# A graph network on one core: operand splits of the dense stages in three pieces, first products by source block, edge weights prepared on GpSimd

## The edit

- The input of a stage is split in three pieces (blocks 0 to 7, 8 to 19, 20 to 24) in place of two halves. In stages 0 to 2 the casts and subtractions for the next stage are placed among the work on the last groups of the stage (`tail`), and a layer norm of a group stands apart from its projection (`norm_group`). Ahead of stages 4 and 5 all pieces are split once the instance norm is done; ahead of stage 0 the layer norm goes piece by piece.
- The products of the first two target groups go by source block: piece 0 for both groups, then piece 1, then piece 2. The other groups are as before.
- The 25 sums for the out-degrees stand at other places: 11 in stage 0, 8 in stage 1 (four ahead of its first group's sum), 6 in stage 2 (four ahead of the first). The degrees are finished at iteration 4 of stage 2, not 6.
- The zeros in the weights of the edge layers, the split of their bias and the copy of `X1` go from VectorE to GpSimd, where they stand after the last scatter and before the first `cast_sources`. TensorE starts the edge layers on two summed groups of rows rather than four; ScalarE takes its first two attribute copies earlier.

The diff, cut to its core (the split of `BE2` on GpSimd is five operations in a row, of which the first is shown):

```diff
@@
 PW = 3 * D + 2
-HALF = (NB + 1) // 2
-HALVES = (slice(0, HALF), slice(HALF, NB))
+PARTS = (slice(0, 8), slice(8, 20), slice(20, NB))
+AT_BEGIN = ((0, 0), (0, 1), (1, 0), (0, 2), (1, 1), (1, 2), (2, 0), (2, 1), (2, 2))
+AT_TAIL = ((0, 0), (0, 1), (0, 2), (1, 0), (1, 1), (1, 2), (2, 0), (2, 1), (2, 2))
+ALL_DONE = ((0, 0), (1, 0), (0, 1), (0, 2), (1, 1), (2, 0), (1, 2), (2, 1), (2, 2))
+SPLITS = (AT_BEGIN,) + (AT_TAIL,) * 3 + (ALL_DONE,) * 2
 CHUNKS = ((0, 8), (8, 16), (16, NB))
-COUNTED = 6
+COUNTED = 4
+OUT_SUMS = {(0, 0): 3, (0, 1): 2, (0, 2): 2, (0, 3): 2, (0, 4): 2, (1, 0): 4, (1, 1): 1, (1, 2): 1, (1, 3): 1, (1, 4): 1,
+    (2, 0): 4, (2, 1): 1, (2, 2): 1}
 EARLY = 16
@@
+def source_at(i, piece, k):
+    return 9 * i + SPLITS[i].index((piece, k)) + 1
+def cast_at(i, piece, k):
+    return 6 * i + [e for e in SPLITS[i] if e[1] < 2].index((piece, k)) + 1
 def loads_by(q):
@@
                         in_=staged[:, k % 2, j, :], in_offset=None).then_inc(slotted[k % 2], 16)
+            prepare_weights()
             bucket_edges()
@@
             rounds(pool, gathers, s == 0)
+    def prepare_weights():
+        for j in range(2):
+            pool.wait_ge(slotted[j], 16 * STAGED * (CHUNKED // 2))
+        pool.wait_ge(adj_free, 1)
+        nc.gpsimd.memset(W1[0:D, :, 1, :], 0.0).then_inc(hidden_weights_ready, 1)
...
+        nc.gpsimd.memset(W1[D:P, :, 0, :], 0.0).then_inc(hidden_weights_ready, 1)
...
+        for r in range(4):
+            rows_of = slice(ED * r, ED * (r + 1))
+            nc.gpsimd.memset(W1Z[rows_of, :, r // 2, 1 - r % 2, :], 0.0).then_inc(edge_weights_ready, 1)
...
+            nc.gpsimd.memset(W1Z[rows_of, :, 1 - r // 2, :, :], 0.0).then_inc(edge_weights_ready, 1)
...
+        for r in range(2):
+            nc.gpsimd.memset(WE2[D * r:D * (r + 1), :, 1 - r, :], 0.0).then_inc(edge_weights_ready, 1)
...
+        nc.gpsimd.memset(BE2s[:, :, :], 0.0).then_inc(edge_weights_ready, 1)
...
+        pool.wait_ge(late, 16 * len(narrow_weights))
+        nc.gpsimd.tensor_copy(BE2p[:, 0, :, :], BE2[:, :, :]).then_inc(edge_weights_ready, 1)
...
+        for r in range(3):
+            nc.gpsimd.tensor_copy(BE2s[32 * r:32 * r + 1, :, :], BE2p[32 * r:32 * r + 1, r, :, :])\
...
+        pool.wait_ge(rows_in, len(CHUNKS))
+        nc.gpsimd.tensor_copy(X1[:, :, :], normed).then_inc(first_rows_kept, 1)
@@
         high_rows(3)
+        keep_attr(0)
         mid_rows(2)
+        keep_attr(1)
         mid_rows(3)
         for s in range(-6, ALL_STEPS + 10):
-            if s % 2 == 0 and s // 2 + 3 < PAIRED:
+            if s % 2 == 0 and 2 <= s // 2 + 3 < PAIRED:
                 keep_attr(s // 2 + 3)
@@
-        splits = [0]
-        def split(scaled):
...
+        def cast_part(i, piece, k):
+            b = PARTS[piece]
+            act.wait_ge(rest_in, source_at(i, piece, k))
+            of = cat[:, b, D:2 * D] if i >= 3 or k else cat[:, b, 0:D]
+            nc.scalar.activation(parts[:, b, k * D:(k + 1) * D], of, ACT.Copy)\
+              .then_inc(parts_ready if k == 2 else cast, 1)
+        def root_group(g):
+            root(stat[:, 1, 0:dims(g)[1] + (QUAD if g == NQ - 1 else 0)], eps5)
+        root(stat[:, 1, 0:8], eps5)
+        cast_part(0, 0, 0)
+        root(stat[:, 1, 0:12], eps5)
+        for piece, k in AT_BEGIN[1:5]:
+            cast_part(0, piece, k)
+        root(stat[:, 1, 0:5], eps5)
+        for piece, k in AT_BEGIN[5:]:
+            cast_part(0, piece, k)
         for s in range(DENSE):
-            for it in range(1, NQ + 2):
+            for it in range(1, NQ - 1):
                 if s == 2 and it == COUNTED:
                     root(stat[:, 6, :], zero)
-                if it <= NQ:
-                    copy_cat(s, it - 1)
-                if s in (1, 2) and it >= 2 and it != NQ:
-                    root(stat[:, 1, 0:dims(it - 2)[1] + (QUAD if it > NQ else 0)], eps5)
+                copy_cat(s, it - 1)
+                if s in (1, 2) and it >= 2:
+                    root_group(it - 2)
+            copy_cat(s, NQ - 2)
             if s >= 3:
+                copy_cat(s, NQ - 1)
                 root(part[:, 4:5], eps3)
-            if s < DENSE - 1:
-                split(s >= 2)
+                if s < DENSE - 1:
+                    for piece, k in ALL_DONE:
+                        cast_part(s + 1, piece, k)
+                continue
+            cast_part(s + 1, 0, 0)
+            copy_cat(s, NQ - 1)
+            cast_part(s + 1, 0, 1)
+            if s > 0:
+                root_group(NQ - 3)
+            cast_part(s + 1, 0, 2)
+            for k in range(3):
+                cast_part(s + 1, 1, k)
+            if s > 0:
+                root_group(NQ - 1)
+            for k in range(3):
+                cast_part(s + 1, 2, k)
@@
-            for g in range(NQ + 2):
-                if g < NQ:
-                    b0, n = dims(g)
-                    wait(pe, nb_taken, s * NQ + max(0, g - 1))
-                    for b in range(n):
-                        lo = (b0 + b) * P
-                        m = min(P, ACOLS - lo)
+            def product(g, b, c):
+                lo = (g * QUAD + b) * P
+                m = min(P, ACOLS - lo)
+                at = g % 2 * 2 * BANK + b * (BANK // 2)
+                return nc.tensor.matmul(agg_ps[0:m, at:at + PW], adj[:, c, lo:lo + m], parts[:, c, :],
+                                        start=c == 0 and (b % 2 == 0 or g >= 2), stop=c == NB - 1,
+                                        skip_group_check=g < 2)
+            def first_groups():
+                wait(pe, nb_taken, s * NQ)
+                for i, blocks in enumerate(PARTS[:-1]):
+                    pe.wait_ge(parts_ready, s * len(PARTS) + (i + 1))
+                    for c in range(blocks.start, blocks.stop):
+                        for g in range(2):
+                            for b in range(QUAD):
+                                product(g, b, c)
+                pe.wait_ge(parts_ready, s * len(PARTS) + len(PARTS))
+                for g in range(2):
+                    for c in range(PARTS[-1].start, NB):
+                        for b in range(QUAD):
+                            last = product(g, b, c)
+                    last.then_inc(nb_ready, 1)
+            first_groups()
+            for g in range(1, NQ + 2):
+                if 2 <= g < NQ:
+                    wait(pe, nb_taken, s * NQ + (g - 1))
+                    for b in range(dims(g)[1]):
                         for c in range(NB):
-                            if g == 0 and b == 0 and c in (0, HALF):
-                                pe.wait_ge(parts_ready, s * 2 + (1 if c == 0 else 2))
-                            at = g % 2 * 2 * BANK + b * (BANK // 2)
-                            last = nc.tensor.matmul(agg_ps[0:m, at:at + PW], adj[:, c, lo:lo + m],
-                                                    parts[:, c, :], start=c == 0, stop=c == NB - 1)
+                            last = product(g, b, c)
                     last.then_inc(nb_ready, 1)
@@
             if l == 0:
-                pe.wait_ge(hidden_weights_ready, 1)
+                pe.wait_ge(hidden_weights_ready, 2 if wide == 1 else 1)
+                if wide == 1:
+                    pe.wait_ge(late, 16 * len(narrow_weights))
             for u in range(UNITS):
@@
                     pe.wait_ge(attr_back[q % RING], loads_by(q))
+            if n == 0:
+                pe.wait_ge(edge_weights_ready, 19)
             wait(pe, y_done, n - 1)
@@
                 pe.wait_ge(dst_in[q % RING], loads_by(q))
+            if n == 0:
+                pe.wait_ge(h_summed, 4)
             pe.wait_ge(low_done, n + 1)
@@
-        pe.wait_ge(edge_weights_ready, 1)
-        pe.wait_ge(h_summed, 4)
+        pe.wait_ge(h_summed, 2)
         for s in range(-6, ALL_STEPS + 2):
@@
                 link(V.tensor_copy(BE2s[32 * r:32 * r + 1, :, :], BE2p[32 * r:32 * r + 1, r, :, :]))
-        def unit_weights():
...
@@
-        splits = [0]
-        def split(scaled):
...
+        def split_part(i, piece, k):
+            b = PARTS[piece]
+            scaled = i >= 3
+            if k == 0 and scaled:
+                V.tensor_tensor(neighbours[:, b, :], own[:, b, :], per_node(dinv[:, b]), ALU.mult)\
+                 .then_inc(rest_in, 1)
+            elif k == 0:
+                wait(v, rest_in, source_at(i, piece, 0) - 1)
+                v.sem_inc(rest_in, 1)
+            else:
+                of = own if k == 1 and not scaled else neighbours
+                v.wait_ge(rest_in, source_at(i, piece, k - 1))
+                v.wait_ge(cast, cast_at(i, piece, k - 1))
+                V.tensor_tensor(neighbours[:, b, :], of[:, b, :], parts[:, b, (k - 1) * D:k * D], ALU.subtract)\
+                 .then_inc(rest_in, 1)
...
             v.wait_ge(slots_empty, 16 * FILLS)
-            norm(own, X[:, :, :], neighbours, True)
-            split(False)
+            for piece, b in enumerate(PARTS):
```

(100 more changed lines are left out.)

## The program it belongs to

```python
h = relu(layernorm(x))
x = x + sage(sage(h))            # stages 0, 1: h @ Ws + mean_of_neighbours(h) @ Wn + b
h = relu(layernorm(x))
x = x + relu(mean(h) @ Wl + h @ Wr + b)          # stage 2
h = relu(layernorm(x))
for i in range(3):                               # stages 3, 4, 5, self loops left out
    T = segment_sum(w[:, None] * h[row], col)    # w = -dinv[row] * dinv[col], dinv from out-degrees
    h = instance_norm(h @ W0[i].T + T @ W1[i].T + b[i])   # mean and variance over all nodes
x = x + relu((h_last + h_first) / 2)
h = relu(layernorm(x))
for l in range(5):                               # the edge layers
    hh = leaky(h @ W1[l] + b1[l]) @ W2[l] + b2[l]
    e = leaky(edge_attr @ We1[l] + be1[l]) @ We2[l] + be2[l]
    h = layernorm(h + segment_sum(hh[src] * e * dot_scale[l], dst) * res_w[l])
x = x + h
```

## Where the time went without the edit

| | before |
|---|---|
| time, median of 3 | 2345.05 us (2337.07 to 2346.7) |
| profiled execution: time, span | 2338.44 us, 2336.6 us |
| PE / PEld busy | 1971.2 (84%) / 1639.4 (70%) us |
| VectorE (DVE) busy | 1826.7 us (78%) |
| GpSimd (POOL) busy | 1573.8 us (67%) |
| ScalarE (ACT) busy | 1149.0 us (49%) |
| dense products (L1212) | x3750, 336.9 us busy, from 277.0 to 751.8 us |
| sums of `outs` (L1893) | 3.44 us each, 25 of them |
| cast of one half (L1122) | 872 ns median, x36 |

### Its profile

How to read it: one execution, slowest core, us unless ns; L and a number is a source line. 1 busy time by engine, 2 the same in 40 slices (tenths; PEclk the granted TensorE clock), 3 DMA queues, 4 the chain that set the end, 5 groups by cost and what they waited for, 6 DMA issues and landing times.

```text
span 2336.6 us, 62436 instructions
## 1 busy us (share of the span) xinstructions
PE 1971.2 (84%) x23587; PEld 1639.4 (70%) x23588; DVE 1826.7 (78%) x3056; ACT 1149.0 (49%) x1992; POOL 1573.8 (67%) x1444
## 2 busy tenths in 40 slices
PE   2466589659779388888879999999999999999996
PEld 0234489659769266766768888888887887888885
DVE  8888896682442679878878988898888978898886
ACT  3577401111110277777765555555555555555553
POOL 1577777227773057777656777777777777777776
PEclk9998799879889699999999999999999999999998
DMA  6121121002110123333324343333433333333332
GB/s 242 23 27 25 24 29 27 11 3 30 23 27 12 48 94 112 117 116 109 102 93 140 116 130 112 122 118 123 128 114 119 118 128 116 117 123 123 123 123 57
DMA packets 229870, 207.10 MB, mean 89 GB/s; under 512 B 135939, under 2 KB 144387, under 8 KB 228587
## 3 DMA queue, kind: packets, MB, share of 16 engines
q1 hardware_dynamic: 216299, 196.33, 28.3%
q0 software_dynamic: 13312, 7.27, 1.4%
HBM read 151.39 MB, written 52.13 MB: 87 GB/s over the span
## 4 chain that ended last, share of the span: by engine, by line
PE 35%; POOL 34%; DVE 14%; ACT 9%; issue 7%; DMA 1%; POOLq 1%; DVEq 0%; SPq 0%; ACTq 0%
POOL adj L771 15%; POOL adj L776 15%; PE agg_ps L1212 12%; ACT adj L955 7%; PE e_ps L1419 5%; PE agg_ps L1440 4%; PE agg_ps L1460 3%; PE z_ps L1408 3%; POOL adj L784 2%; PE agg_ps L1194 2%; DVE X L1815 2%; DVE outs L1893 1%; PE agg_ps L1185 1%; PE agg_ps L1187 1%; PE e_ps L1228 1%
## 5 line engine op out<-in xcount | busy, mean ns | idle before, releaser
L776 POOL TENSOR_TENSOR adj<-adj 128x512 bf16<-128x512 f32 x410 | 506.1, 1234 | 322.3 <-ACT adj L955 322.3
L742 POOL DMA_INDIRECT slots<-staged,slot_at x416 | 435.3, 1046 | 193.0 <-issue 130.2
L771 POOL TENSOR_TENSOR adj<-adj 128x512 f32<-128x512 f32 x410 | 529.8, 1292 | 8.5 <-ACT adj L950 8.1
L955 ACT ACTIVATE adj<-adj 128x512 bf16<-128x512 f32 x410 | 258.8, 631 | 517.5 <-POOL adj L771 515.6
L1419 PE MATMUL e_ps<-adj 128*128 128x128 f32 x3280 | 448.7, 280 | 6.3 <-DVE adj L2072 3.4
L1419 PEld LDWEIGHTS e_ps<-adj 128*128 128x128 f32 x3280 | 407.3, 193 | 36.1 <-issue 30.7
L2086 DVE SCALAR_TENSOR_TENSOR adj<-adj 128x512 f32<-128x512 f32 x410 | 394.2, 961 | 4.5 <-ACT adj L944 4.5
L1212 PE MATMUL agg_ps<-parts,adj 128*128 128x194 bf16 (+1 forms) x3750 | 336.9, 252 | 67.2 <-ACT parts L1122 67.2
L1212 PEld LDWEIGHTS agg_ps<-parts,adj 128*128 128x128 bf16 (+1 forms) x3750 | 329.9, 101 | 70.0 <-ACT parts L1122 68.1
L1460 PEld LDWEIGHTS agg_ps<-adj 128*128 128x128 fp8e4 x3280 | 260.1, 98 | 168.5 <-issue 157.6
L1440 PE MATMUL agg_ps<-adj 128*128 128x64 bf16 x9840 | 377.3, 193 | 0.0
(11 more groups left out here) (291 smaller groups left out, 2259.6 us busy)
## 6 DMA issues: line engine op xcount, KB each, us to landing
adj<-turned_attr SPq DMA_DIRECT2D x164, 256.0 KB, 3.0
adj<-hot_sources SPq DMA_DIRECT2D x164, 256.0 KB, 3.7
adj<-hot_targets_in SPq DMA_DIRECT2D x164, 256.0 KB, 2.7
slots<-cat SPq DMA_DIRECT2D x8, 1394.0 KB, 18.0
adj<-slots SPq DMA_DIRECT2D x41, 272.0 KB, 3.5
turned_attr<-adj SPq DMA_DIRECT2D x41, 256.0 KB, 3.5
hot_sources<-adj SPq DMA_DIRECT2D x41, 256.0 KB, 2.0
hot_targets_in<-adj SPq DMA_DIRECT2D x41, 256.0 KB, 2.5
```

What stands on the lines that cost most here:

```text
L742: nc.gpsimd.indirect_dma_start(out=slots, out_offset=bass.IndirectOffsetOnAxis(ap=slot_at[:, t:t + 1], axis=0), in_=staged[:, k % 2, j, :] ...
L771: nc.gpsimd.tensor_tensor(rest_u[:, u % 2, :, :], msg_u[:, u % 2, :, :], parts_u[:, u % 3, :, 0, :], ALU.subtract).then_inc(rest_done, 1)
L776: nc.gpsimd.tensor_tensor(parts_u[:, u % 3, :, 2, :], rest_u[:, u % 2, :, :], parts_u[:, u % 3, :, 1, :], ALU.subtract).then_inc(low_done, 1)
L955: nc.scalar.activation(parts_u[:, n % 3, :, 1, :], rest_u[:, n % 2, :, :], ACT.Copy)\
```

## Forecast, written ahead of the run

The prediction took TensorE's waits for VectorE at dense-stage boundaries and the edge start as the loss. Dense 10 + 6 + 12 + 3 + 5 = 36 plus 6 at the edge layers made 42 us: 2302 us, range 2284 to 2320.

## Timing with the edit

Faster: a run takes 1.8% less time than it did.

| | before | after |
|---|---|---|
| time, median | 2342.49 us (2337.07 to 2346.7, one run more than above) | 2300.81 us (2297.7 to 2303.23) |
| profiled execution: span | 2336.6 us | 2296.0 us |
| TensorE busy | 1971.2 us | 1968.5 us |
| VectorE busy | 1826.7 us | 1826.6 us |
| GpSimd busy | 1573.8 us | 1587.4 us |

The ratio is 0.9822 (95% interval 0.98 to 0.9844): 41.7 us faster. No engine has less to do (every engine's busy time is the same within 1%); the gain is all waiting.

The account below looks back on a forecast made before the run.

Parts of the forecast that it names:

- 36 us in the dense stages: Dense stages: gains of 10, 6 and 12 us for stages 0 to 2, then 3 and 5 from smaller first pieces.
- 6 at the start of the edge layers: Start of edge layers: weight preparation moved to GpSimd gives about 9 us, less some 3 us of slowed VectorE.
- The step that failed in the dense sum: Between stages 0 and 1: only the last group's sum, transpose and projection should stay, a gain of 10 us.
- such a backlog: Stage entry after stages 1 and 2: VectorE still has the last piece's norm and split and four sums of 3.44 us each.
- Stages 1 and 2: Boundaries between stages 1 and 2, and 2 and 3: gains of 6 and 12 us, norm and a piece still first.
- The stall of 5 to 10 us: After the boundary behind stage 1: VectorE's backlog stalls the third group by 5 to 10 us, leaving 6 us gain.
- Self loops on GpSimd: After stage 2: self loops on GpSimd still hold VectorE's multiply for 5.7 us, and TensorE; 12 us gain counted.
- The smaller boundaries: Smaller first pieces give 3 us ahead of stage 0 and 2.5 us ahead of each of stages 4 and 5.
- The step that failed at the edge layers: Start of edge layers: of TensorE's 12.9 us wait for weight preparation about 9 go, less some 3, so 6 us.
- The 9 us: Start of edge layers: GpSimd prepares the weights during the last instance norm, so about 9 us of TensorE's wait go.
- The loss to GpSimd's work beside VectorE: Start of edge layers: VectorE slowed by GpSimd at work on the norm's path, some 3 us lost.

Follow-up runs that it names:

- The dense part alone: Kernel before with only the dense-stage changes (three pieces, tail, first groups' order, moved degree sums, separate norm), weights still on VectorE: 2316.76 us, ratio 0.9899.
- the edge part alone: Kernel before with only edge weights prepared on GpSimd, edge layers begun on two summed groups, and earlier attribute copies: 2321.52 us, ratio 0.9931.

## Review

### Why the time was forecast rightly and two of its steps were not

The forecast was 2302 us, from 36 us in the dense stages and 6 at the start of the edge layers; 2300.8 us was measured. That the total fits is luck: two misses cancel. The dense part alone gave 23.0 us in place of 36, the edge part alone 18.2 in place of 6.

**The cause of the gain.** TensorE stood still between dense stages and before the first edge products, while VectorE worked off things that could be done elsewhere or later. With the operand split placed beside the last groups of a stage, and in three pieces, the boundaries behind stages 0, 1 and 2 shrank from 16.8, 21.9 and 31.5 us to 4.9, 10.1 and 16.8. With the weights of the edge layers prepared on GpSimd, the way from the last dense product to the first edge step shrank from 81.9 to 64.4 us. All engines' busy times are the same within 1%.

**The step that failed in the dense sum: the cycle of stage 0, from first product to first product, was to lose 10 us; it lost 0.3.** The boundary behind it shrank by 11.9 us, as thought, but the stage itself became 11.6 us longer, and the forecast had no term for that. TensorE finished the first two groups' products at 295.1 us and then waited 8.56 us, because VectorE still had the split of the last pieces, 7.2 us of self-loop products and sums, and 10.35 us of three degree sums ahead of the first group's sum. The wait cost more than its length: the clock that TensorE was granted stood at 0.50 (1.2 GHz) right behind it, and the next hundred products took 10.33 us, at 0.83 on average, where the hundred after them took 8.67 at 1.00 (2.4 GHz). The forecast knew of such a backlog, but priced it, at 5 to 10 us, only for the boundary behind stage 1.

With the eleven degree sums ahead of the first groups cut to 8 columns, which leaves most of their work out, stages 0 to 2 took 61.5, 60.4 and 61.0 us inside rather than 71.8, 63.8 and 68.8, and the kernel 2279.07 us in place of 2300.81. So of the 38.4 us that the three boundaries gave, 22.8 went back inside the stages, and these sums took nearly all of it (21.5).

What held TensorE up is the place of the sums in VectorE's queue, and only in stage 0 also the amount of VectorE's work. VectorE was busy 62.5 of 71.8 us in stage 0, which is more than the 61.5 us that the stage took with the short sums. In stages 1 and 2 it was busy 52.2 of 63.8 and 50.7 of 68.7 us, and waited 5.1 and 11.1 us for TensorE's later groups. A kernel with the sums placed later in these two stages was not run.

**Stages 1 and 2.** Their cycles were to lose 6 and 12 us and lost 8.9 and 6.5. The stall of 5 to 10 us, charged once, was met in stage 2, which VectorE enters with the norm and split of the last piece and four sums: 8.3 us more inside. Stage 1, entered with four sums but no norm, became 2.9 us longer. The boundaries themselves gave 11.8 us behind stage 1, so that boundary and stall together gave 3.5 where 6 was counted, and 14.7 behind stage 2, where 12 was.

**Self loops on GpSimd.** The forecast said that GpSimd's subtraction of the self loops would still hold VectorE behind stage 2, and it did. A VectorE product of 128x256 (the second line) took 6.09 us; the same line took 0.42 in the norms of other groups:

```profile
495.29 0.42 DVE L1917 TENSOR_TENSOR cat<-X,stat 128x256 f32<-128x256 f32 x1
495.74 6.09 DVE L1918 TENSOR_TENSOR cat<-cat 128x256 f32<-128x256 f32 x1
```

GpSimd ran its two operations on `adj` from 495.38 us for 6.63 us. The delay of 5.7 us lies on the way to the last transpose of the stage, which waited 8.0 us for VectorE, so it is likely part of why this boundary is still 16.8 us; no run leaves it out. The Trainium skill, SBUF — State Buffer, section "Who interferes with whom", states that a VectorE instruction with two SBUF inputs contends with a GpSimd instruction that reads SBUF. The trace agrees: the long product has both inputs in SBUF and lies beside a GpSimd operation with two SBUF inputs.

**The smaller boundaries.** 3 us ahead of stage 0 and 2.5 ahead of stages 4 and 5 each were forecast; 1.1, 1.6 and 2.3 us were measured, and stage 5 is 1.3 shorter. Splitting in pieces touches only the chain of casts, not the instance norm ahead of it. It pays through the order by source block: with the first two groups' products group by group again, stage 4 took 81.6 us from its first product to that of stage 5, 81.8 in the kernel before and 79.5 in the changed one.

**The step that failed at the edge layers: 9 us won and 3 lost were forecast; 17.4 were won.** The 9 us were VectorE's preparation of the edge weights, and that term was about right: with this work alone put back on VectorE the kernel took 2309.58 us, 8.8 more, and the way to the first edge step grew by 11.4. What was missing is a term for the two memsets of the hidden weights. They last 1.2 us, but stood behind the whole layer norm in VectorE's queue, so in the kernel before TensorE's first hidden product waited 5.9 us for them:

```profile
PE e_ps L1322 <- DVEq L1735: 5.9, 1, 5.9
```

With these two memsets alone put back, that wait was there again and the way grew by 6.2 us (one execution). A short operation is worth what waits behind its place in the queue.

**The loss to GpSimd's work beside VectorE was over-priced, at 3 us.** From the last dense product to the start of the layer norm VectorE took 17.9 us before and 18.0 after, although GpSimd ran 13 memsets there. The first layer norm of the edge layers, beside GpSimd's casts and subtractions of the bias, took 10.8 us in place of 10.2. The operation that grew most in it is the second of these lines:

```profile
749.39 0.68 DVE L2368 TENSOR_REDUCE stat<-X 128x8 f32<-128x512 f32 x1
...
751.44 1.12 DVE L2372 SCALAR_TENSOR_TENSOR cat<-stat,X 128x512 f32<-128x512 f32 x1
```

It took 0.69 us in the kernel before. Behind the norm one more, of 128x512 beside GpSimd's copy of `X1`, took 1.28 us in place of 0.69. The same section of the Trainium skill says that a GpSimd instruction which only writes does not contend with such a VectorE instruction; the trace agrees, with memsets from 732.6 to 740.2 us beside VectorE products of 1600 elements at 1.82 us, the same as before.

**Products by source block.** The forecast did not price this apart. With the products group by group again the kernel took 2319.51 us, 18.7 more. In stage 3, where the last piece is cast some 12 us after the first, it is worth 11.0 us; ahead of stages 4 and 5, 2 to 3 each; in stages 1 and 2, 2.2 and 1.8; in stage 0, where TensorE waits for VectorE's queue either way, nothing.

### What to carry to other kernels

When a wait of one engine at a boundary is removed, look at once at what the other engine still has queued behind the boundary: here 22.8 of 38.4 us went back inside the stages, nearly all of it behind VectorE's degree sums, and the profile before held all the durations needed to see it (3.44 us a sum, and a queue that can be laid beside the 18.5 us of the first 200 products). Price a moved operation by what waits behind its place in the queue, not by its duration: 1.2 us of memsets gave 6.2. When a forecast of several terms comes out right, run the parts alone, since two wrong terms may have cancelled.

### What the runs showed of the hardware that was not expected

Thirteen memsets on GpSimd beside VectorE's work cost VectorE next to nothing (18.0 us for the stretch, 17.9 before), while GpSimd operations that read made single VectorE operations longer: 6.09 us in place of 0.42 for the worst. A memset is about as fast on GpSimd: one of 32x640 took 0.62 us there (1.33 once) and 0.59 on VectorE. A cast or a copy is not: a cast of 128x320 to bf16 took 0.45 to 0.83 us against 0.33, and the copy of 128x1600 elements 1.85 against 0.98.

A wait of 8.56 us cost TensorE about 2 us more behind it: 10.33 us for the next hundred products in place of 8.67, and 1.11 for four transposes in place of 0.66. With the wait cut to 0.33 us both were back at 8.67 and 0.66.
